# Second layer: projection matmuls dealt out evenly over the attention steps

### What is the reference?

```python
xn = _layernorm(x)
q, k, v = xn @ Wq.T + bq, xn @ Wk.T + bk, xn @ Wv.T + bv     # 16 heads of 64
p = softmax(q @ k.T / sqrt(64), causal)                      # each head
s = (p @ v) @ Wo.T + bo
g = silu(xn @ sign(weight).T)
x = x + s * g
```

### What was edited?

The fills are cut into single matmuls. `PARTS` gives each step an even share of its phase's matmuls, so that a unit may begin in one step and end in a later one; `FILLS` lists a unit at the step in which its last matmul falls. The nine gate units of a block stay whole behind the phase's last step. TensorE runs its share after the step's output matmuls, but before them where they are the first of a pass. The exponential has four buffers in place of three, so `E_act` waits for outputs four steps back. Output halves of a phase are run three phases behind it, with 24 halves in the last phase (before: two behind, with 16 in the last).

```diff
+OUT_OF = {3: (0,), 4: (1,), 5: (2,), 6: (3,), 7: (4, 5, 6)}
 def fill_order():
-        for p in range(NPR):
-            a, b = len(items) * p // NPR, len(items) * (p + 1) // NPR
-            for i, x in enumerate(items[a:b]):
-                at = 1 if i < 2 else 1 + (i - 1) * (n - 1) // (b - a - 1)
-                fills[t0 + n * p + at].append(x)
+        for d in range(n):
+            a, b = EC * len(items) * d // n, EC * len(items) * (d + 1) // n
+            while a < b:
+                x, c = items[a // EC], min(b, EC * (a // EC + 1))
+                parts[d0 + d].append((x, a % EC, c - EC * (a // EC)))
+                if c % EC == 0:
+                    whole[d0 + d].append(x)
+                a = c
...
-    PT = [m(1024) for _ in range(3)]
+    PT = [m(1024) for _ in range(4)]
...
-    def u_pe(e, C, u):
+    def u_pe(e, C, u, a=0, b=EC):
...
-            for ec in range(EC):
+        for ec in range(a, b) if u < 34 else ():
...
-        mm.then_inc(u_ps, 1)
+        if b == EC:
+            mm.then_inc(u_ps, 1)
...
-        if t >= 3:
-            e.wait_ge(h_O, t - 2)
+        if t >= 4:
+            e.wait_ge(h_O, t - 3)
...
-    def fill_pe(e, kind, a, b):
-        (u_pe if kind == "u" else o_pe)(e, a, b)
+    def fill_pe(e, d):
+        for (kind, x, y), a, b in PARTS[d]:
+            (u_pe if kind == "u" else o_pe)(e, x, y, a, b)
...
-        for t in range(2 * NT1 + 2):
-            if t < 2 * NT1:
-                S_pe(e, t)
-            if t >= 2:
-                O_pe(e, t - 2)
-            if t < 2 * NT1:
-                for x in FILLS[t]:
-                    fill_pe(e, *x)
+        for d in range(ND + 2):
+            if d < ND:
+                S_pe(e, d)
+            begins = d >= 2 and ATT[d - 2][10]
+            if begins and d < ND:
+                fill_pe(e, d)
+            if d >= 2:
+                O_pe(e, d - 2)
+            if not begins and d < ND:
+                fill_pe(e, d)
```

More of the change, by code:

```diff
@@ L122, in spread @@
     return out
+ND = 2 * NT1
+OUT_OF = {3: (0,), 4: (1,), 5: (2,), 6: (3,), 7: (4, 5, 6)}
 def fill_order():
[L129 to L135, removed]
-        for p in range(NPR):
-            a, b = len(items) * p // NPR, len(items) * (p + 1) // NPR
-            for i, x in enumerate(items[a:b]):
-                at = 1 if i < 2 else 1 + (i - 1) * (n - 1) // (b - a - 1)
-                fills[t0 + n * p + at].append(x)
[L141 to L146, removed]
+    parts, whole = {d: [] for d in range(ND)}, {d: [] for d in range(ND)}
+    for P in range(8):
+        units = [("u", P + 1, u) for u in range(26)] if P < 7 else []
+        halves = [("o", j, h) for Q in OUT_OF.get(P, ()) for j in range(4 * Q, 4 * Q + 4)
+                  for h in range(2)]
+        items, d0, n = spread(units, halves), T0[P], T0[P + 1] - T0[P]
+        for d in range(n):
[6 more added lines that the diff above has]
+                a = c
+        if P < 7:
+            rest = [("u", P + 1, u) for u in range(26, NU)]
+            parts[d0 + n - 1] += [(x, 0, EC) for x in rest]
+            whole[d0 + n - 1] += rest
+    return parts, whole
+PARTS, FILLS = fill_order()
 FIRST_UNITS = [(0, u) for u in range(NU)]
-FILL_LIST = [("u", C, u) for C, u in FIRST_UNITS] + [x for t in range(2 * NT1) for x in FILLS[t]] + [
+FILL_LIST = [("u", C, u) for C, u in FIRST_UNITS] + [x for d in range(ND) for x in FILLS[d]] + [
     ("o", j, h) for j in range(28, 32) for h in range(2)]
@@ L1601, in bank_free_pe @@
             e.wait_ge(o_ev, 2 * a + b + 1)
-    def u_pe(e, C, u):
+    def u_pe(e, C, u, a=0, b=EC):
         n, ps = NU * C + u, bank("u", C, u)
[L1605 to L1611, removed]
-        xT = c_xT[C % 2]
-        if u < 16:
-            W, oc = (Wq, Wk)[u // 8], u % 8
-            for ec in range(EC):
-                mm = e.matmul(grp(ps, 128), W[:, D * ec + 128 * oc:D * ec + 128 * oc + 128],
[L1617 to L1630, removed]
@@ new lines, in u_pe @@
+        if a == 0:
+            if u == 0:
+                e.wait_ge(c_in[C % 2], slot(C))
+            if n == 0:
+                e.wait_ge(g_ev, NSUB * NT)
+            if C == 0 and u in (0, 8, 16, 26):
+                e.wait_ge(l1_in[(0, 8, 16, 26).index(u)], 16)
+            bank_free_pe(e, "u", C, u)
+            if u in (24, 25):
+                e.wait_ge(u_sqd, n_sqd(C, u))
+            if u == 34:
+                e.wait_ge(b_out, C + 1)
+        xT = c_xT[C % 2]
+        if u == 34:
+            mm = e.matmul(ps[:, 0:8], ones8, b_dg, start=True, stop=True)
@@ new lines, in u_pe @@
+        for ec in range(a, b) if u < 34 else ():
+            first, last = ec == 0, ec == EC - 1
+            if u < 16:
+                W, oc = (Wq, Wk)[u // 8], u % 8
+                mm = e.matmul(grp(ps, 128), W[:, D * ec + 128 * oc:D * ec + 128 * oc + 128],
+                              grp(xT, D)[:, :, 128 * ec:128 * ec + 128], start=first, stop=last)
+            elif u in (24, 25):
+                mm = e.matmul(ps[0:8, :], bsel[:, 8 * ec:8 * ec + 8], u_sqk[u - 24][ec],
+                              start=first, stop=last)
+            else:
+                W, i = (Wv, u - 16) if u < 24 else (Wf, u - 26)
+                t, half = i // 2, i % 2
@@ L1631, in u_pe @@
                 mm = e.matmul(ps, xT[:, D * t + 128 * ec:D * t + 128 * ec + 128],
                               W[:, D * ec + 512 * half:D * ec + 512 * half + 512],
-                              start=(ec == 0), stop=(ec == EC - 1))
-        mm.then_inc(u_ps, 1)
+                              start=first, stop=last)
+        if b == EC:
+            mm.then_inc(u_ps, 1)
     def u_dve(e, C, u):
@@ L1795, in O_pe @@
                 mm = e.matmul(ps_o[i][64 * h:64 * h + 64, 512 - w:512], W,
-                              PT[t % 3][:, 512 * h:512 * h + w], start=first, stop=last)
+                              PT[t % 4][:, 512 * h:512 * h + w], start=first, stop=last)
         mm.then_inc(h_O, 1)
@@ L1804, in E_act @@
         e.wait_ge(h_S, t + 1)
-        if t >= 3:
-            e.wait_ge(h_O, t - 2)
-        e.activation(grp(PT[t % 3], 512)[:, :, 0:w], grp(ps_s[t % 2], 512)[:, :, 0:w], AF.Exp,
+        if t >= 4:
+            e.wait_ge(h_O, t - 3)
+        e.activation(grp(PT[t % 4], 512)[:, :, 0:w], grp(ps_s[t % 2], 512)[:, :, 0:w], AF.Exp,
                      bias=b_sh[:, 8 * C + p:8 * C + p + 1], scale=0.125).then_inc(h_E, 1)
@@ L1811, in mask_dve @@
         if ATT[t][7]:
-            pv = grp(PT[t % 3], 512)[:, :, 0:128]
+            pv = grp(PT[t % 4], 512)[:, :, 0:128]
             e.wait_ge(h_E, t + 1)
@@ L1864, in o_sp, with o_pe @@
         e.dma_start(out=o_g1[z], in_=g1_d[128 * j:128 * j + 128, :]).then_inc(o_gin[z], 16)
[L1866 to L1872, removed]
+    def o_pe(e, j, half, a=0, b=EC):
+        if a == 0:
+            if half == 0:
+                e.wait_ge(o_in[j % 2], slot(j))
+            if j == 0 and half == 0:
+                e.wait_ge(l1_in[4], 16)
+            bank_free_pe(e, "o", j, half)
+        for oc in range(a, b):
             mm = e.matmul(bank("o", j, half), ot[j % 2][:, 128 * oc:128 * oc + 128],
@@ L1875, in o_pe @@
                           start=(oc == 0), stop=(oc == EC - 1))
-        mm.then_inc(o_ps, 1)
+        if b == EC:
+            mm.then_inc(o_ps, 1)
     def o_dve(e, j, half):
@@ L1935, in _ @@
             visit_sp(e, *x)
-        for t in range(2 * NT1):
-            if t == T0[2]:
+        for d in range(ND):
+            if d == T0[3]:
                 o_sp(e, 0)
-            bl, v, first = ATT[t][0], ATT[t][1], ATT[t][10]
+            bl, v, first = ATT[d][0], ATT[d][1], ATT[d][10]
             if first:
@@ L1942, in _ @@
                     visit_sp(e, *x)
-            for x in FILLS[t]:
+            for x in FILLS[d]:
                 fill_sp(e, *x)
@@ L1956, in _ @@
             proj_dve(e, C, u)
-        for t in range(2 * NT1 + 2):
-            if t < 2 * NT1:
-                mask_dve(e, t)
-            if t >= 2:
-                on_dve(e, t - 2)
-            if t < 2 * NT1:
-                for x in FILLS[t]:
+        for d in range(ND + 2):
+            if d < ND:
+                mask_dve(e, d)
+            if d >= 2:
+                on_dve(e, d - 2)
+            if d < ND:
+                for x in FILLS[d]:
                     fill_dve(e, *x)
@@ L1978, in _ @@
             proj_act(e, C, u)
[L1979 to L1985, removed]
+        for d in range(ND + 2):
+            if d < ND:
+                E_act(e, d)
+            if d >= 2:
+                rinv_act(e, d - 2)
+            if d < ND:
+                for x in FILLS[d]:
                     fill_act(e, *x)
```

### What does the profiler show before the change?

How to read it: one execution, slowest core, us unless ns; L and a number is a source line. 1 busy time by engine, 2 the same in 40 slices (tenths; PEclk the granted TensorE clock), 3 DMA queues, 4 the chain that set the end, 5 groups by cost and what they waited for, 6 DMA issues and landing times.

```text
span 3268.7 us, 49708 instructions; the slowest of 8 cores (3254.1 to 3268.7 us)
## 1 busy us (share of the span) xinstructions
PE 2747.1 (84%) x15566; PEld 1232.5 (38%) x15566; DVE 2077.6 (64%) x3157; ACT 1859.4 (57%) x2468; POOL 300.2 (9%) x512
## 2 busy tenths in 40 slices
PE   3366655678677999999999998799999999999996
PEld 2233333333333444444444444333333333333332
DVE  7899999965564787777887888443342326434233
ACT  5677777765454244444444444346676773567794
POOL 0000011110010000000000000121111112111100
PEclk9977777789888999999999999899999999999998
DMA  7433354443765112212212122645455436745564
GB/s 235 139 110 121 112 172 163 151 134 113 265 235 204 42 53 77 75 56 75 73 61 75 57 76 92 218 126 141 134 126 157 119 95 194 189 134 133 140 180 146
DMA packets 321764, 424.87 MB, mean 130 GB/s; under 512 B 215132, under 2 KB 225372, under 8 KB 319334
## 3 DMA queue, kind: packets, MB, share of 16 engines
q1 hardware_dynamic: 278310, 276.43, 30.1%
q0 software_dynamic: 43200, 145.26, 12.5%
HBM read 276.39 MB, written 145.23 MB: 129 GB/s over the span
## 4 chain that ended last, share of the span: by engine, by line
PE 60%; issue 17%; DVE 11%; ACT 6%; DMA 5%; DVEq 0%; SPq 0%; ACTq 0%; POOL 0%; POOLq 0%
PE ps_o L1795 9%; PE ps_u L1397 8%; PE ps_o L1404 8%; PE ps_s L1419 7%; PE ps_u L1616 6%; PE ps_u L1631 6%; PE ps_s L1777 6%; DVE mem L436 3%; PE ps_u L1873 3%; PE ps_s L1246 2%; PE ps_s L534 2%; DMA s_tm<-mem 2%; DMA mem<-x_in 1%; DVE mem L434 1%; ACT mem L1807 1%
## 5 line engine op out<-in xcount | busy, mean ns | idle before, releaser
L1807 ACT ACTIVATE mem<-ps_s,front_small 128x1024 bf16<-128x1024 f32 (+3 forms) x640 | 591.8, 991 | 283.8 <-PE ps_s L1777 281.9
L534 PE MATMUL ps_s<-identb_sb,mem 128*128 128x128 bf16 x2016 | 184.6, 249 | 235.5 <-ACT mem L564 103.4
L1397 PE MATMUL ps_u<-mem 128*128 128x512 bf16 (+1 forms) x1536 | 337.8, 363 | 4.6 <-DMA mem<-xqT 4.6
L1419 PE MATMUL ps_s<-mem 128*128 128x512 bf16 x1408 | 339.5, 384 | 0.0
L1404 PE MATMUL ps_o<-mem 128*128 128x512 bf16 (+1 forms) x1536 | 336.4, 362 | 0.0
L1493 ACT ACTIVATE mem<-ps_u 128x512 f32<-128x512 f32 x192 | 107.8, 562 | 380.8 <-PE ps_u L1397 239.0
L534 PEld LDWEIGHTS ps_s<-identb_sb,mem 128*128 128x128 bf16 x2016 | 153.6, 112 | 287.0 <-issue 266.7
L1531 DVE TENSOR_TENSOR mem<-mem,ps_o 128x512 f32<-128x512 f32 x192 | 123.1, 641 | 208.3 <-PE ps_o L1404 124.3
L1616 PE MATMUL ps_u<-mem 128*128 128x512 bf16 x1024 | 243.3, 385 | 12.6 <-DVE mem L1643 12.5
L1795 PE MATMUL ps_o<-mem 128*64 128x512 bf16 (+3 forms) x1280 | 239.6, 370 | 14.9 <-DVE mem L1837 6.9
L1631 PE MATMUL ps_u<-mem 128*128 128x512 bf16 x1024 | 232.5, 380 | 9.0 <-ACT mem L1677 8.5
(11 more groups left out here) (184 smaller groups left out, 3963.4 us busy)
## 6 DMA issues: line engine op xcount, KB each, us to landing
mem<-x_in SPq DMA_DIRECT2D x64, 512.0 KB, 4.1
mem<-x_in SPq DMA_DIRECT2D x16, 1024.0 KB, 8.1
s_tm<-mem POOLq DMA_DIRECT2D x32, 512.0 KB, 4.7
mem<-s_tm SPq DMA_DIRECT2D x32, 512.0 KB, 5.6
x<-mem POOLq DMA_DIRECT2D x32, 512.0 KB, 7.3
g<-mem POOLq DMA_DIRECT2D x32, 512.0 KB, 3.5
mem<-x SPq DMA_DIRECT2D x32, 512.0 KB, 5.7
mem<-g SPq DMA_DIRECT2D x32, 512.0 KB, 7.2
```

The costliest lines, as they stand in the source:

```text
L534: mm = e.transpose(ps[:, 128 * b:128 * b + 128], x[:, 128 * b:128 * b + 128], identb)
L1397: mm = e.matmul(grp(pb[n % 2][:, 0:nw], 128), xT[:, 128 * ec:128 * ec + 128], gu_cols(w_g, ec, si), start=(ec == 0), stop=(ec == EC - 1))
L1419: mm = e.matmul(grp(pb[4 + half], 128), f_hT[d % 2][:, 128 * ic:128 * ic + 128], w_d.rearrange("p (c i r) -> p c i r", i=IC, r=128)[:, 4 * ...
L1807: e.activation(grp(PT[t % 3], 512)[:, :, 0:w], grp(ps_s[t % 2], 512)[:, :, 0:w], AF.Exp, bias=b_sh[:, 8 * C + p:8 * C + p + 1], scale=0.12 ...
```

### What were the times without the change?

| | |
|---|---|
| median of the timed runs | 3283.78 us |
| the profiled execution: its span, slowest core | 3268.7 us |
| TensorE busy / VectorE / ScalarE | 84% / 64% / 57% |
| first to last exponential of layer 2 (L1807) | 2151.0 to 3225.9 us |
| TensorE busy, windows from 2200 to 3200 us | 96% to 99% |
| ScalarE busy in the same windows | 43% to 88% |
| granted clock in the same windows | 1.00 |
| exponential, 128x1024, median of one (L1807) | 1114 ns |
| evacuating multiply, mean of one (L1837) | 692 ns |
| unit end markers (L1626), within 10 us | 2140, 2230, 2340, 2500, 2690, 2790, 2920, 3070 |

### What was predicted before the run?

The prediction took TensorE to bound the second layer's attention. From 3284 us it took 35 for exponential waits and added 50 for switches and 53 for evacuation stalls: 3352 us, range 3300 to 3385.

### Faster or slower?

New time over old: 1.0418, so slower.

The kernel became slower by 4.2%: the ratio to the kernel before is 1.0418, with a 95% interval of 1.0388 to 1.0448, which is some 137 us at 3284 us. The forecast was 3352 us with a range of 3300 to 3385; two executions took 3413.4 and 3417.1 us.

The account below looks back on a forecast made before the run.

Parts of the forecast that it names:

- Switches: Second layer's attention: 480 more changes between projection and half-array attention matmuls, at 0.1 us each, add about 50 us.
- Evacuation waits: First output matmul of a pass waits for the last pass's evacuation, stalling up to 1.5 us; about +53 us.
- Exponential waits: TensorE's waits on ScalarE's exponential in the second layer's attention vanish, as steps with projection work outlast it; about -35 us.
- 1041 us of TensorE work: Priced work of 640 steps and 314 units in the second layer's 1077 us, leaving some 35 us of exponential waits.
- Output halves moved to the last phase: Moving eight output halves from the third phase to the last is neutral once TensorE paces both.
- the fourth exponential buffer: In the second layer's attention one more exponential buffer brings nothing, as TensorE paces.

### Why was the prediction wrong, though the direction was right?

The change made the kernel 137 us slower; the forecast of +68 us had the direction and two of the causes, but half the size. The main cause is that dealing the projection work out evenly uncovered the evacuation at the end of each pass (waits on it went from 6.9 to 79.8 us), and that these waits also took TensorE's clock down (none of the second layer at half clock before, 55 to 68 us of it after). With the reciprocal moved ahead of one exponential, and nothing else, the waits fell to 41.2 us, the half-clock time to 3 to 10 us, and the second layer's stretch from 1214 to 1153 us.

The 137 us can be split by pricing every distance between the starts of two successive matmuls at what that kind of transition costs at full clock, and calling the rest a wait (worked out from the traces, slowest core, good to a few us): 44 us of transitions, 76 us at the first outputs of passes, 26 us more in front of projection matmuls, and 9 us less in front of the others. The clock's part is spread over the last three.

- **Switches, forecast +50 us: nearly right, measured 44.** The forecast counted 480 more places at which the full-array projection matmuls meet the half-array attention matmuls; it is 463 (177 to 640 steps). From the last projection matmul to a score pair the distance is 0.312 us against 0.216 us inside a unit. With cut units but a covered evacuation, the first seven phases took 28 us more than with whole ones, for 283 more such steps. The Trainium skill, page "TensorEngine Tiling (Array Packing)", section Key Properties, has it that a change of tiling mode drains TensorE; the longer distance at each switch agrees with that.
- **Evacuation waits, forecast +53 us: mis-sized, measured +73** (6.9 to 79.8). The forecast took the evacuation to need about 3 us from the last output matmul of a pass. The trace of the kernel after shows 3.3 us from 2602.74 to 2606.07, of which the shares and the score pair cover 1.5, and the kernel before had shown as much: there the end of the reciprocal (2551.34) and 0.69 us of multiply, counted from the start of the covering units at 2548.68, already make 3.35 us. With the phases counted from 0 to 7, a pass waits 2.1 us on average in phase 7 and 1.9 in phases 2 and 3, where 1.5 was forecast (phase 6 has 1.5), and in the two phases of eight steps, 1 and 5, it waits 1.5 and 1.1, not 1.0 and 0.6.
- **The clock, absent from the forecast: some 20 to 30 us.** Before, the granted clock was 1.00 through all eight phases; after, each core spent 55 to 68 us of them at 0.50 (1.2 GHz), most of it in the three phases whose passes wait 1.9 us or more. Work that runs at half clock for so long loses at most half of that time, 27 to 34 us. Halving the waits with the cuts kept took the half-clock time to 3 to 10 us and gave 39 us less of waits but 61 us less of time, so 22 us beyond the waits. Without any cuts, but with uncovered evacuations (128 us of waits), half-clock time was 229 to 368 us and the time 3529 us and more. With cut units and a covered evacuation the granted clock read 1.00 over the first seven phases. So it is the waits, not the cuts, that lower the clock. The Trainium skill's page "TensorE: Matmul & The Clock Gate", section "HAM oscillation — how this bites in real kernels", tells of a kernel that waits 3 to 5 us for a DMA in every round of its loop and so pays for the return to full rate in each. The trace agrees, with a pass as the round, in 17 of the 24 passes of the three phases that wait longest, and here waits of 1.9 to 2.4 us were enough.
- **Exponential waits, forecast -35 us: gained, and mostly given back elsewhere.** By the same pricing, the excess in front of scores and outputs (first outputs apart) was 34 us before and 8 us with the reciprocal moved ahead, where the clock is back, so 26 us did go. But the excess in front of projection matmuls rose from 12 to 32 us: with work in every step, it is now these that meet a bank or a tile that isn't ready. The forecast had put such waits at nothing. Net some 5 us. That the 34 lies so close to the forecast's 35 is partly luck: it counted 314 units in the steps where the list holds 301, and so had 1041 us of TensorE work where the same pricing gives 1024.
- **Output halves moved to the last phase, forecast neutral: not measured alone.** In the changed kernel's last phase no wait for input tiles shows on the slowest core. With whole units put back and all else of the change kept the kernel took 3296.6 us, 0.6% over before: 12.5 us gained in phase 2, 18 to 28 us lost in the last. There the halves do wait for their input tiles (11.4 us on the slowest core).

The sum failed, then, at three terms: the evacuation, 20 us short; the waits of projection matmuls, put at nothing, which took back some 20 us of the gain from the exponential; and the clock, 20 to 30 us, which it lacked. The forecast gave the fourth exponential buffer no worth, and no run tested it alone.

### What carries over to other kernels?

Filler work is worth most where the critical engine would otherwise wait for a chain through other engines; here two whole units (3.55 us) behind a pass hid a chain of 3.3 to 3.4 us, and an even deal over all steps, which left 1.5 us of work there, took that cover away. Before spreading work, list the longest dependency of each period and leave enough work beside it, and count the switches between full-array and half-array matmuls that each piece adds. Price a new wait on TensorE at more than its length where it is long enough to take the clock down: here 39 us of waits, taken off passes that waited 1.1 to 2.1 us, were worth 61 us. And look for what can start the chain earlier before moving work: the reciprocal one place ahead in ScalarE's order halved the waits.

### What did the runs show of the hardware?

- Waits of 1.9 to 2.4 us, once in a pass of 22 to 27 us, were followed by stretches of 3.4 us (once 6.8) at half clock in phases 2, 3 and 7 (6, 4 and 7 passes of 8, slowest core), though the engine was busy for nearly all the rest of the pass. In phase 6, with waits of 1.5 us on average, the clock stayed at 1.00 on the same core, and three of the other seven spent 3.4 us at half clock in that phase. With the reciprocal moved ahead, at waits of 0.2 to 1.4 us, the whole second layer had one to three stretches a core. With whole units and no cover, 2.7 us of waiting sent the two pairs of output matmuls from a distance of 0.24 us to one of 0.40.
- A switch from full-array to half-array matmuls cost 0.09 to 0.10 us: the distance was 0.312 us in front of a score pair and 0.306 to 0.309 in front of an output pair, against 0.216 inside a unit.
- A page of the profile can hide all this: TensorE's busy share reads 84% before and 83% after, and 95% in the last phase before (139.83 of 147 us), where the forecast's own pricing finds some 13 us of waits on the exponential. The distances between starts and the list of waits show it.
